# A fused attention and expert block on one core: the router turned round, one tanh and the first weight casts moved

## The chip, the cores and the metric

One core of a Trainium2 chip runs the whole program. The metric is device time in microseconds. The engines of the core each run their own list of instructions, in the order written, and wait for one another through semaphores: TensorE (PE, matmul; its weight loads are shown as PEld), VectorE (DVE), ScalarE (ACT), GpSimd (POOL) and SyncE (SP), which here only starts transfers.

## The reference

Sixteen batches of 256 tokens with 256 features. Layer norm and masked grouped attention (16 query heads, 4 key heads) against a second tensor, then a second layer norm and a feed-forward part. Of that part the change touches the router and what stands beside it:

```python
x1 = x + silu(conv and pointwise product of x)
logits = x1 @ router_w.T + router_b            # 8 experts
top_v, top_i = top_k(logits, 2)
top_w = softmax(top_v)
ye = silu(x1 @ expert_w + expert_b)            # all 8 experts
moe_out = (sum of rw * ye) @ out_w.T + out_b   # rw holds top_w at top_i
h = rmsnorm(x1 + moe_out)
out = h + up(gelu(down(h)))
```

## The kernel before

Products that need full precision are done with three matmuls (`mm3`, L972 to L974): an operand is split into a high part and a rest, and hi*hi, hi*lo and lo*hi are added up in PSUM. The high part is an ACT copy (`..._hi`, L537), the rest a subtraction on DVE or POOL (`..._lo`).

Every engine runs the same pipeline of bodies, b = -1 to 18; b = 4 to 13 is a loop of two bodies per turn, the others are written out. Body b works on four batches at once: `Fr` projects keys and queries of batch b+1, `A` is the attention of batch b, `M1` takes batch b-1 from the attention's output through the convolution to the router, `M2` takes batch b-2 through the experts, the output product, the rms norm (h) and the down product, `M3` finishes batch b-3 (up product, output). No scheduler decides anything: the order on each engine is the order in the source.

On PE the middle of a body reads: scores_T(2), the router, values(1), scores_T(3), values(2), the transposes of h, values(3), the transposes of the next x (xT), the down product. `scores_T(r)` writes transposed scores for two of eight chunks, ACT takes the exponential of each chunk (L533, `exp_chunk`), `values(r)` (L1039) multiplies them with V. values(2) writes the PSUM bank in which the router's logits stand, so it waits for `topi_ready`, the end of DVE's index search in those logits.

The router before: for each half of the tokens the stationary operand is u (the tokens, 128 columns), the moving one the router weights (8 columns); six matmuls and one bias matmul per half, 14 in all. The logits come out with tokens on partitions. DVE then works, in this order: h (L922, waits for POOL's rstd of the rms norm, L474), the largest eight (L929), their indices (L934). POOL subtracts the two largest (top_d), ACT takes a tanh of that between the exponentials of chunks 5 and 6 (L675), POOL makes the expert weights (top_w, hot, rw), then hx (L504) and gl_lo (L507); gl_lo also waits for ACT's gelu copy gl_hi, and PE's up product in the next body waits for gl_lo.

At the start: SP loads x and the masks of all batches; DVE turns the masks into rows (L716 to L724), then does layer norm of batch 0. SP waits for the mask rows (`mask_ready`), stores them, and only behind that come, in its one queue, the biases, the other weights and then x and context of batch 1 (L283, L285). POOL fills constants with memsets. `alive` (L728) needs the masks and a small PE product. The late weights lie in a part of the tile `work`; ACT copies their high part (`w_hi`, two instructions) in body -1 ahead of `xT_hi` of batch 1; DVE subtracts for `w_lo` at the end of body -1 (2064 columns, L949) and of body 0 (4096 columns, the experts, L953).

Of the kernel before, what the change touches and what calls it, by code (L numbers as in the profile page):

```python
# [56 lines left out]
POOL_CONSTS = 11  # L57
# [19 lines left out]
def build(nc, a, out):  # L77
# [11 lines left out]
    with ctx:  # L89
# [5 lines left out]
        def carve(*dims):  # L95
# [96 lines left out]
        u_lo = sb("u_lo", [P, 2, NK, T], F32R)  # L192
        top_v = sb("top_v", [P, NT, 8])
# [36 lines left out]
            u_ready u_hi_ready u_lo_ready rt_mm topv_ready topi_ready topd_ready th_ready rw_step rw_ready  # L230
# [48 lines left out]
        def _(sp):  # L279
# [45 lines left out]
            def bias_stack():  # L325
                sp.wait_ge(S["bias_step"], 4)
                for n in range(3):
                    for row, col, parts, cols in ((B_EXPERTS, BC_EXPERTS, P, NE * D // P), (B_MOE_OUT, BC_MOE_OUT, P, D // P),
                                                  (B_UP, BC_UP, P, D // P), (B_ROUTER, BC_ROUTER, NE, 1)):
                        sp.dma_start(bias_rows[n:n + 1, row:row + parts * cols],  # L330
                                     bias_t[n][0:parts, col:col + cols]).then_inc(S["bias_rows_in"], 16)
# [48 lines left out]
        def _(pool):  # L380
# [20 lines left out]
            const(g.memset(k_stack[MASK_ROW:ST_ROWS], 1.0), 7)  # L401
            const(g.memset(ones_b, 1.0), 8)
            const(g.memset(bias_rows, 0.0), 9)
            const(g.memset(z, 0.0), 10)
            const(g.memset(v_aug[:, :, :, :, DH:DH + 1], 1.0), 11)
            pool.wait_ge(S["id_ready"], 3)

# [14 lines left out]
            def body(b, p):  # L422
# [3 lines left out]
                if isinstance(b, int) and b == -1:  # L426
                    ln1_scale(0)
                if Fr:
# [84 lines left out]
        def _(act):  # L513
# [34 lines left out]
            def body(b, p):  # L548
# [100 lines left out]
                if isinstance(b, int) and b == -1:  # L649

                    act.wait_ge(S["w_in"], 16 * (len(W_SIZES) - 2))
                    copy(w_hi[:, EARLY:MIDDLE], w_late[:, 0:MIDDLE - EARLY], "w_hi_ready")
                    act.wait_ge(S["wx_in"], 16)
                    copy(w_hi[:, MIDDLE:], w_late[:, MIDDLE - EARLY:], "wx_hi_ready")
# [14 lines left out]
                if A:  # L669
                    exp_chunk(b, 4)  # L670
                    exp_chunk(b, 5)
                if M1:
# [3 lines left out]
                if A:  # L676
                    exp_chunk(b, 6)
                    exp_chunk(b, 7)
# [3 lines left out]
                if live(b + 2):  # L682
                    first_hi(b + 2)
                if A:
# [16 lines left out]
        def _(dve):  # L701
# [12 lines left out]

            dve.wait_ge(S["mask_in"], 48)
            v.tensor_copy(key_m, key_m8).then_inc(S["mask_step"], 1)  # L716
            v.tensor_copy(qry_m, qry_m8).then_inc(S["mask_step"], 1)
            link(v.tensor_copy(tok_m.rearrange("p b q -> p (b q)"), tok_m8), "mask_step", 3)
            link(v.tensor_reduce(any_key, key_m, axis=AX.X, op=ALU.max), "mask_step", 4)
            link(v.tensor_scalar(key_pen, key_m, -1.0, -MASKED, ALU.add, ALU.mult), "mask_step", 5)  # L720
            v.tensor_scalar(key_row, key_pen, any_key, None, ALU.mult).then_inc(S["mask_ready"], 1)
            v.tensor_scalar(alive_row, qry_m, any_key, None, ALU.mult).then_inc(S["mask_ready"], 1)
            dve.wait_ge(S["id_ready"], 1)
            link(v.tensor_scalar(any_diag, ident[0:B, 0:B], any_key, None, ALU.mult), "mask_step", 6)  # L724
# [67 lines left out]

            def rope_k_part(n, o):
# [21 lines left out]
            def body(b, p):  # L815
# [99 lines left out]
                if L1:  # L915
                    ln1_stats(b + 2, p)
                if M2:
# [6 lines left out]
                if M1:  # L924
                    wait(dve, "rt_mm", m1 + 1)
                    wait(dve, "topd_ready", m1)
                    settled(dve, "dve_settled")
                    for q in range(NT):
                        v.max(top_v[:, q], g_bank[1][:, q * NE:(q + 1) * NE]).then_inc(S["topv_ready"], 1)  # L929
# [3 lines left out]
                    for q in range(NT):  # L933
                        v.max_index(top_i[:, q], top_v[:, q], g_bank[1][:, q * NE:(q + 1) * NE]).then_inc(S["topi_ready"], 1)  # L934
# [12 lines left out]
                if isinstance(b, int) and b == -1:  # L947
                    dve.wait_ge(S["w_hi_ready"], 1)
                    v.tensor_tensor(w_lo[:, EARLY:MIDDLE], w_late[:, 0:MIDDLE - EARLY],  # L949
                                    w_hi[:, EARLY:MIDDLE].bitcast(F32), ALU.subtract).then_inc(S["w_lo_ready"], 1)  # L950
                if isinstance(b, int) and b == 0:
                    dve.wait_ge(S["wx_hi_ready"], 1)
                    v.tensor_tensor(w_lo[:, MIDDLE:], w_late[:, MIDDLE - EARLY:],  # L953
                                    w_hi[:, MIDDLE:].bitcast(F32), ALU.subtract).then_inc(S["wx_lo_ready"], 1)
# [5 lines left out]
        def _(pe):  # L960
            t = nc.tensor

            pe.wait_ge(S["mask_step"], 6)
# [108 lines left out]
            def body(b, p):  # L1072
# [59 lines left out]
                if M1:  # L1132
                    if isinstance(b, int) and b == 1:
                        pe.wait_ge(S["w_lo_ready"], 1)
                        pe.wait_ge(S["bias_rows_in"], 192)
# [77 lines left out]
                if M1:  # L1213
# [90 lines left out]
```

## Time and profile before

| what | value |
|---|---|
| median of 3 runs | 825.7 us (820.98 to 827.12) |
| the profiled execution | 821.88 us, its span 820.1 us |
| PE busy | 684.5 us (83% of the span) |
| DVE, ACT, POOL busy | 61%, 56%, 32% |
| mean granted PE clock | 0.937 |

Matmuls are pipelined, so a busy PE is not a PE at its peak; a matmul's listed duration is its latency, and the time that one costs in a row of them is the distance from one start to the next. In the views an arrow and a name in square brackets tell how long the engine sat idle before an instruction and what ended that.

### The profile page before, as it was taken

The numbers are of one execution on the slowest core, as the hardware profiler recorded it, in microseconds if no ns is written. First come the engines' busy times: TensorE is split into PE (matmuls) and PEld (weight loads), VectorE is DVE, ScalarE is ACT, GpSimd is POOL, SyncE is SP. The second block draws the span as 40 slices with busy tenths as digits, with TensorE's granted clock in tenths as the row PEclk, the third lists the DMA queues.
The fourth block names the chain that finished last, engine by engine and source line by source line (L and its number), as shares of the span: only waits on it lengthen the run. The fifth ranks groups of instructions, "written<-read, shape, count | busy, mean of one in ns | idle before, by whom it ended". The sixth has DMA issues, their size and how long they took to land.

```text
span 820.1 us, 13783 instructions
## 1 busy us (share of the span) xinstructions
PE 684.5 (83%) x4226; PEld 473.2 (58%) x4226; DVE 501.2 (61%) x1060; ACT 456.7 (56%) x727; POOL 260.1 (32%) x435
## 2 busy tenths in 40 slices
PE   2466689999989898989899898989898998978684
PEld 2323446565747575766666575657666664746453
DVE  6356548475766667585757575775857574653431
ACT  1333365756566665657575656556575756565432
POOL 4221142424234252424242432524242424122301
PEclk9558599999999999999999999999999999999885
DMA  5650313131221202131313122121313030000000
GB/s 177 131 99 15 55 35 54 36 66 36 49 54 38 64 26 44 45 54 34 66 34 63 38 42 59 29 43 42 54 34 66 9 65 11 27 2 14 0 14 13
DMA packets 48802, 37.63 MB, mean 46 GB/s; under 512 B 7840, under 2 KB 39744, under 8 KB 48640
## 3 DMA queue, kind: packets, MB, share of 16 engines
q1 hardware_dynamic: 47408, 36.56, 20.9%
q10 hardware_dynamic: 1360, 0.66, 0.5%
q8 instruction: 17, 0.28, 0.1%
q14 instruction: 17, 0.14, 0.1%
HBM read 16.98 MB, written 4.21 MB: 26 GB/s over the span
## 4 chain that ended last, share of the span: by engine, by line
PE 46%; issue 16%; DVE 13%; POOL 11%; ACT 10%; SPq 1%; ACTq 1%; DMA 1%; POOLq 1%; DVEq 0%
PE e L972 8%; PE e L974 7%; PE e L973 7%; DVE mx L753 5%; PE sc L1007 4%; PE e L977 4%; PE g L1039 3%; ACT work L533 3%; DVE work L894 2%; POOL work L504 2%; PE g L972 2%; POOL hot L495 2%; PE sc L1024 2%; PE g L974 2%; PE g L973 2%
## 5 line engine op out<-in xcount | busy, mean ns | idle before, releaser
L753 DVE TENSOR_REDUCE mx<-sc 128x4 f32<-128x1024 f32 x128 | 153.1, 1219 | 19.8 <-PE sc L1007 19.6
L526 ACT ACTIVATE work<-e 128x512 f32<-128x512 f32 x128 | 74.5, 594 | 106.7 <-PE e L977 106.7
L533 ACT ACTIVATE work<-sc 128x1024 f32<-128x1024 f32 x128 | 124.3, 1028 | 7.4 <-PE sc L1024 6.9
L972 PE MATMUL e<-w_hi,u_hi 128*128 128x512 f32 x256 | 112.6, 440 | 0.0
L1007 PE MATMUL sc<-k_stack,q_stack 97*128 97x256 bf16 x512 | 79.6, 286 | 35.9 <-DVE mx L753 35.7
L974 PE MATMUL e<-w_hi,u_lo 128*128 128x512 f32 x256 | 103.1, 403 | 0.0
L973 PE MATMUL e<-w_lo,u_hi 128*128 128x512 f32 x256 | 102.0, 398 | 0.0
L769 DVE SCALAR_TENSOR_TENSOR work<-work,rw 128x256 f32<-128x256 f32 x224 | 93.9, 483 | 12.7 <-ACT work L526 7.1
L1024 PE MATMUL sc<-q_stack,k_stack 99*128 99x512 bf16 x256 | 72.5, 397 | 23.5 <-ACT work L533 13.6
L1007 PEld LDWEIGHTS sc<-k_stack,q_stack 97*128 97x128 bf16 x512 | 49.8, 102 | 57.1 <-DVE mx L753 43.3
L1039 PE MATMUL g<-work,v_aug 128*32 128x512 f32 x512 | 70.3, 621 | 2.9 <-ACT work L533 2.8
L977 PE MATMUL e<-bias_rows,ones_b 128*128 128x512 bf16 (+1 forms) x192 | 69.6, 362 | 0.0
L745 DVE TENSOR_TENSOR hT_lo<-e,hT_hi 128x512 fp32r<-128x512 f32 x32 | 22.1, 692 | 77.5 <-ACT hT_hi L537 77.5
L456 POOL TENSOR_TENSOR cv_lo<-work,cv_hi 128x512 fp32r<-128x512 f32 x16 | 20.6, 1291 | 131.4 <-ACT cv_hi L537 131.4
L1024 PEld LDWEIGHTS sc<-q_stack,k_stack 99*128 99x128 bf16 x256 | 20.3, 100 | 72.1 <-ACT work L533 43.5
L974 PEld LDWEIGHTS e<-w_hi,u_lo 128*128 128x128 f32 x256 | 48.8, 191 | 11.3
L972 PEld LDWEIGHTS e<-w_hi,u_hi 128*128 128x128 f32 x256 | 49.3, 192 | 6.6
L973 PEld LDWEIGHTS e<-w_lo,u_hi 128*128 128x128 f32 x256 | 49.2, 192 | 6.3
L922 DVE SCALAR_TENSOR_TENSOR work<-e,rstd,norm_w 128x256 f32<-128x256 f32 x32 | 14.0, 480 | 60.1 <-POOL rstd L474 60.1
L461 POOL TENSOR_TENSOR work<-z,work 128x512 f32<-128x512 f32 x16 | 22.5, 1404 | 78.4 <-ACT work L638 78.4
L537 ACT ACTIVATE onT_hi<-g 128x512 fp32r<-128x512 f32 x16 | 9.6, 599 | 58.7 <-PE g L983 58.7
L977 PEld LDWEIGHTS e<-bias_rows,ones_b 128*128 128x128 bf16 x192 | 18.8, 98 | 37.4 <-issue 35.8
(178 smaller groups left out, 1581.6 us busy)
## 6 DMA issues: line engine op xcount, KB each, us to landing
q_stack<-qk_t SPq DMA_DIRECT2D x186, 64.0 KB
xin<-in_x_tok SPq DMA_DIRECT2D x16, 256.0 KB, 3.0
ctxin<-in_ctx_T SPq DMA_DIRECT2D x16, 256.0 KB, 3.2
xres<-in_x_tok SPq DMA_DIRECT2D x16, 256.0 KB, 3.9
out_y<-work SPq DMA_DIRECT2D x16, 256.0 KB, 2.0
k_stack<-qk_t SPq DMA_DIRECT2D x96, 32.0 KB
work<-in_w_experts SPq DMA_DIRECT2D x1, 2048.0 KB, 9.4
rope_q<-in_rope_q SPq DMA_DIRECT2D x1, 512.0 KB, 3.5
```

Source lines behind the costliest of these rows:

```text
L461: g.tensor_tensor(u, z[:, :, 2:T + 2], sp_, ALU.add).then_inc(S["u_ready"], 1)
L526: s.activation(ys[:, e % 4].rearrange("p a d -> p (a d)"), e_bank[e % 2], ACT.Silu).then_inc(S["ys_ready"], 1)
L533: s.activation(probs[:, r % 2, 2 * (c % 2):2 * (c % 2) + 2].rearrange("p g n -> p (g n)"), sc[c % 2], ACT.Exp).then_inc(S["exp_ready"], 1)
L753: v.tensor_reduce(mx[:, q, R * g:R * g + R], sc[(c + 1) % 2].rearrange("p (r n) -> p r n", r=R), axis=AX.X, op=ALU.max).then_inc(S["max_re ...
L769: v.scalar_tensor_tensor(acc[:, q], src, weight, acc[:, q], ALU.mult, ALU.add).then_inc(S["comb_step"], 1)
L972: t.matmul(dst, l_hi, r_hi, start=start, stop=False)
L973: t.matmul(dst, l_hi, r_lo, start=False, stop=False)
L974: return t.matmul(dst, l_lo, r_hi, start=False, stop=stop)
L977: return t.matmul(dst, ones_b, bias_rows[:, at:at + n], start=False, stop=stop)
L1007: last = t.matmul(sc[(c + 1) % 2][:, r * T:(r + 1) * T], q_stack[0:S_ROWS, p, R * g + r, q * P:(q + 1) * P], k_stack[0:S_ROWS, p, g], star ...
L1024: last = t.matmul(sc[c % 2][:, i * 512:(i + 1) * 512], k_stack[0:ST_ROWS, p, g, kt * P:(kt + 1) * P], q_stack[0:ST_ROWS, p, R * g + 2 * ha ...
L1039: last = t.matmul(g_bank[half][32 * g:32 * g + 32], v_aug[:, p, kt, g], probs[:, r % 2, g], start=(kt == 0), stop=(kt == NT - 1))
```

## The change

Five things are done.

1. The router's operands change places: the weights (8 columns) are stationary and the tokens (256 columns) move; six matmuls in all. The logits come out as 8 rows of 256 in PSUM. DVE adds the bias from a column while it copies them into the SBUF tile `logit` (zero in its other rows), and PE turns that with two 128x128 transposes, which stand behind values(1) and ahead of scores_T(3). DVE's bias add stands ahead of h; the search for the largest now waits for the transposes. Three of twelve small bias DMAs on SP go.
2. ACT's tanh stands behind the exponentials of chunks 6 and 7.
3. ACT's copies for `w_hi` stand behind `xT_hi` of batch 1, at the end of body -1.
4. DVE's two subtractions for `w_lo` stand together in the middle of body 0, behind the statistics of batch 2's x.
5. At the start DVE does the statistics of x first, then only what `alive` needs, then `alive` and the high/low split of w_q, then the mask rows, then xn; POOL does the memsets of k_stack, bias_rows, z and logit behind the first rstd.

```diff
+            def later_consts():
+                const(g.memset(k_stack[MASK_ROW:ST_ROWS], 1.0), 9)
+                const(g.memset(bias_rows, 0.0), 10)
+                const(g.memset(z, 0.0), 11)
+                const(g.memset(logit, 0.0), 12)
...
                 if isinstance(b, int) and b == -1:
                     ln1_scale(0)
+                    pool.wait_ge(S["ln1_rstd"], 1)
+                    later_consts()
...
-                if M1:
-                    wait(act, "topd_ready", m1 + 1)
-                    wait(act, "rw_step", 7 * m1)
-                    s.activation(top_th, top_d, ACT.Tanh, scale=0.5).then_inc(S["th_ready"], 1)
                 if A:
                     exp_chunk(b, 6)
                     exp_chunk(b, 7)
+                if M1:
+                    wait(act, "topd_ready", m1 + 1)
+                    wait(act, "rw_step", 7 * m1)
+                    s.activation(top_th, top_d, ACT.Tanh, scale=0.5).then_inc(S["th_ready"], 1)
...
                 if isinstance(b, int) and b == -1:
-                    ln1_stats(0, 0)
                     alive()
+                    mask_rows()
                     ln1_apply(0, 0)
...
+                if M1:
+                    wait(dve, "rt_mm", m1 + 1)
+                    wait(dve, "logit_mm", m1)
+                    v.tensor_scalar(logit[0:NE], g_bank[1][0:NE, 0:T], bias_c[0:NE, BC_ROUTER:BC_ROUTER + 1], None,
+                                    ALU.add).then_inc(S["logit_ready"], 1)
...
                 if M1:
-                    wait(dve, "rt_mm", m1 + 1)
+                    wait(dve, "logit_mm", m1 + 1)
...
-                    for q in range(NT):
-                        at = g_bank[1][:, q * NE:(q + 1) * NE]
-                        for k in range(NK):
-                            mm3(at, u_hi[:, o, k, q * P:(q + 1) * P], u_lo[:, o, k, q * P:(q + 1) * P],
-                                w_k(w_hi, "router")[:, k], w_k(w_lo, "router")[:, k], k == 0, False)
-                        last = bias(at, B_ROUTER, NE)
+                    for k in range(NK):
+                        last = mm3(g_bank[1][0:NE, 0:T], w_k(w_hi, "router")[:, k], w_k(w_lo, "router")[:, k],
+                                   u_hi[:, o, k], u_lo[:, o, k], k == 0, k == NK - 1)
                     last.then_inc(S["rt_mm"], 1)
                 if A:
                     values(b, p, 1)
+                if M1:
+                    wait(pe, "logit_ready", m1 + 1)
+                    for q in range(NT):
+                        last = t.transpose(g_bank[1][:, T + q * P:T + (q + 1) * P], logit[:, q * P:(q + 1) * P], ident)
+                    last.then_inc(S["logit_mm"], 1)
+                if A:
                     scores_T(b, p, 3)
```

On PE, in body 1 (the same in every later body), the router stands between scores_T(2) and values(1). Before:

```order
L1024 MATMUL sc<-q_stack,k_stack 128x512 x4
L972 MATMUL g<-w_hi,u_hi 128x8
L973 MATMUL g<-w_lo,u_hi 128x8
L974 MATMUL g<-w_hi,u_lo 128x8
L972 MATMUL g<-w_hi,u_hi 128x8
L973 MATMUL g<-w_lo,u_hi 128x8
L974 MATMUL g<-w_hi,u_lo 128x8
L977 MATMUL g<-bias_rows,ones_b 128x8
```

These are the first half of the tokens; the same seven follow for the second half, then values(1). Now:

```order
L1037 MATMUL sc<-q_stack,k_stack 128x512 x4
L985 MATMUL g<-u_hi,w_hi 8x256
L986 MATMUL g<-u_lo,w_hi 8x256
L987 MATMUL g<-u_hi,w_lo 8x256
L985 MATMUL g<-u_hi,w_hi 8x256
L986 MATMUL g<-u_lo,w_hi 8x256
L987 MATMUL g<-u_hi,w_lo 8x256
L1052 MATMUL g<-work,v_aug 32x512 x4
L1240 MATMUL g<-ident,logit 128x128 x2
L1037 MATMUL sc<-q_stack,k_stack 128x512 x4
L1052 MATMUL g<-work,v_aug 32x512 x8
```

Fourteen matmuls became six, and two transposes stand between values(1) and scores_T(3).

On DVE, at the start of the program (work is the mask tile here, xn the normed x of batch 0), before:

```order
L716 CAST work<-key_m 16x256
L717 CAST work<-qry_m 16x256
L718 CAST tok_m<-tok_m 128x32
L719 TENSOR_REDUCE any_key<-work 16x1
L720 TENSOR_SCALAR work<-work 16x256
L721 TENSOR_SCALAR key_row<-work,any_key 16x256
L722 TENSOR_SCALAR alive_row<-work,any_key 16x256
L724 TENSOR_SCALAR any_diag<-ident,any_key 16x16
L777 BN_STATS st<-xin 128x6 x2
L783 BN_AGGR mv<-st 128x2 x2
L728 TENSOR_TENSOR alive_tok<-tok_m,e 128x32
L731 TENSOR_TENSOR w_lo<-w_q,w_hi 128x512
```

Then xn follows. Now:

```order
L772 BN_STATS st<-xin 128x6 x2
L778 BN_AGGR mv<-st 128x2 x2
L790 CAST work<-key_m 16x256
L791 TENSOR_REDUCE any_key<-work 16x1
L793 TENSOR_SCALAR any_diag<-ident,any_key 16x16
L794 CAST tok_m<-tok_m 128x32
L723 TENSOR_TENSOR alive_tok<-tok_m,e 128x32
L726 TENSOR_TENSOR w_lo<-w_q,w_hi 128x512
L797 CAST work<-qry_m 16x256
L798 TENSOR_SCALAR work<-work 16x256
L799 TENSOR_SCALAR key_row<-work,any_key 16x256
L800 TENSOR_SCALAR alive_row<-work,any_key 16x256
```

The statistics moved to the front, and the two mask rows, for which SP waits, moved behind alive_tok and the first w_lo; xn still comes last.

On ACT, in body -1, the copies of the late weights stand directly behind the six DMAs of the first query stack before:

```order
L537 ACTIVATE qk_t<-qk_r 128x768
L588 DMA q_stack<-qk_t 8x16x256 x6
L537 ACTIVATE w_hi<-work 128x2064
L537 ACTIVATE w_hi<-work 128x4096
L537 ACTIVATE xT_hi<-g 128x512
```

and now:

```order
L543 ACTIVATE qk_t<-qk_r 128x768
L594 DMA q_stack<-qk_t 8x16x256 x6
L543 ACTIVATE xT_hi<-g 128x512
L543 ACTIVATE w_hi<-work 128x2064
L543 ACTIVATE w_hi<-work 128x4096
```

The copy that the second batch's queries need, xT_hi, changed places with the two long ones.

## Rows read from the trace of the kernel before

**Rows 1.** windows, one body: length, busy us (count) of PE, PEld, DVE, ACT, POOL, granted clock, DMA

```profile
297.00:341.70 44.70, 40.50 (x268) 28.35 (x267) 30.44 (x66) 27.89 (x46) 15.87 (x27) 1.00 0.23 46
```

**Rows 2.** timeline, PE, the router of one body: start, us, engine, line, operation, count

```profile
331.19 0.36 PE L972 MATMUL g<-w_hi,u_hi 128*128 128x8 f32 x1
...
332.79 1.07 PE L1039 MATMUL g<-work,v_aug 128*32 128x512 f32 x8
333.79 1.04 PE L1024 MATMUL sc<-q_stack,k_stack 99*128 99x512 bf16 x4
334.75 1.07 PE L1039 MATMUL g<-work,v_aug 128*32 128x512 f32 x8
```

**Rows 3.** timeline, POOL, DVE and ACT in the same stretch

```profile
332.02 0.70 POOL L474 TENSOR_TENSOR rstd<-ms,minus_half 128x2 f32<-128x2 f32 x1
332.76 0.88 DVE L922 SCALAR_TENSOR_TENSOR work<-e,rstd,norm_w 128x256 f32<-128x256 f32 x2 [3.41 <-POOL rstd L474]
...
334.25 0.17 DVE L934 FIND_INDEX8 top_i<-top_v,g 128x8 uint32<-128x8 f32 x1
...
334.42 0.20 ACT L675 ACTIVATE top_th<-top_d 128x2 f32<-128x2 f32 x1 [1.04 <-POOL top_d L480]
334.59 1.94 ACT L533 ACTIVATE work<-sc 128x1024 f32<-128x1024 f32 x2
```

**Rows 4.** timeline, the end of that body and the next one's first wait on POOL

```profile
336.58 1.06 PE L1039 MATMUL g<-work,v_aug 128*32 128x512 f32 x8 [0.17 <-ACT work L533]
337.68 1.29 POOL L504 TENSOR_TENSOR work<-work,x 128x512 f32<-128x512 f32 x1
...
341.67 0.73 POOL L507 TENSOR_TENSOR gl_lo<-work,gl_hi 128x256 fp32r<-128x256 f32 x1 [2.70 <-ACT gl_hi L537]
...
342.45 0.38 PE L972 MATMUL e<-w_hi,gl_hi 128*128 128x256 f32 x1 [0.36 <-POOL gl_lo L507]
```

**Rows 5.** timeline, the start: memsets on POOL, masks on DVE, SP's queue

```profile
3.48 1.80 POOL L401 MEMSET k_stack<- 3x2048 bf16 x1
...
3.91 1.51 DVE L716 CAST work<-key_m 16x256 f32<-16x256 uint8 x1 [1.82 <-DMA qry_m<-in_qry_mask]
...
5.63 2.29 POOL L403 MEMSET bias_rows<- 128x2568 bf16 x1
5.64 2.31 DVE L718 CAST tok_m<-tok_m 128x32 f32<-128x32 uint8 x1
...
9.38 0.35 SPq L300 DMA_DIRECT2D key_rows<-key_row  x1
...
12.65 0.73 DVE L790 TENSOR_SCALAR xn<-xin,mv,rstd 128x256 f32<-128x256 f32 x2 [1.30 <-POOL rstd L419]
```

**Rows 6.** timeline, the second batch's keys, ACT's weight copy, the second batch's queries

```profile
27.90 2.08 PE L1070 MATMUL e<-ctxin,wk 128*128 128x256 f32 x4 [9.09 <-DMA ctxin<-in_ctx_T]
...
30.46 5.43 ACT L537 ACTIVATE w_hi<-work 128x2064 fp32r<-128x2064 f32 x2 [5.16 <-issue]
...
37.09 2.30 DVE L949 TENSOR_TENSOR w_lo<-work,w_hi 128x2064 fp32r<-128x2064 f32 x1
...
37.22 0.58 PE L972 MATMUL g<-xT_hi,w_hi 128*128 128x256 f32 x1 [4.62 <-DVE xT_lo L745]
```

**Rows 7.** timeline, DVE and PE from the middle of body 0 into body 1

```profile
65.09 0.69 DVE L938 COPY work<-g 128x512 f32<-128x512 f32 x1 [11.94 <-PE g L1039]
...
70.58 4.42 DVE L953 TENSOR_TENSOR w_lo<-work,w_hi 128x4096 fp32r<-128x4096 f32 x1
...
77.65 0.82 PE L983 MATMUL g<-ident,work 128*128 128x128 f32 x4 [4.25 <-DVE work L836]
```

**Rows 8.** timeline, PE: twelve 256-column product matmuls, then the keys' two products at full precision

```profile
320.59 0.36 PE L972 MATMUL g<-cv_hi,w_hi 128*128 128x256 f32 x1
...
321.96 0.28 PE L974 MATMUL g<-cv_hi,w_lo 128*128 128x256 f32 x1
322.08 1.03 PE L1070 MATMUL e<-ctxin,wk 128*128 128x256 f32 x4
```

More of the change, by code:

```diff
@@ L192, in build @@
         u_lo = sb("u_lo", [P, 2, NK, T], F32R)
+        logit = sb("logit", [P, T])
         top_v = sb("top_v", [P, NT, 8])
@@ L400, in _ @@
             const(g.memset(mx_t, 0.0), 6)
[L401 to L405, printed above, removed]
-            pool.wait_ge(S["id_ready"], 3)
+            const(g.memset(ones_b, 1.0), 7)
+            const(g.memset(v_aug[:, :, :, :, DH:DH + 1], 1.0), 8)
+            pool.wait_ge(S["id_ready"], 3)
+            def later_consts():
[3 more added lines that the diff above has]
+                const(g.memset(logit, 0.0), 12)
             def ln1_scale(n):
@@ L648, in body @@
                     copy(flat(cT_hi), e_bank[1], "cT_hi_ready")
[L649 to L654, printed above, removed]
                 if M1:
@@ L671, in body @@
                     exp_chunk(b, 5)
+                if A:
+                    exp_chunk(b, 6)
+                    exp_chunk(b, 7)
                 if M1:
@@ L683, in body @@
                     first_hi(b + 2)
+                if isinstance(b, int) and b == -1:
+                    act.wait_ge(S["w_in"], 16 * (len(W_SIZES) - 2))
+                    copy(w_hi[:, EARLY:MIDDLE], w_late[:, 0:MIDDLE - EARLY], "w_hi_ready")
+                    act.wait_ge(S["wx_in"], 16)
+                    copy(w_hi[:, MIDDLE:], w_late[:, MIDDLE - EARLY:], "wx_hi_ready")
                 if A:
@@ L712, in link @@
                 dve.wait_ge(S[name], value)
[L715 to L724, printed above, removed]
             def alive():
@@ L791, in ln1_apply, with mask_rows @@
                                     ALU.mult).then_inc(S["xn_ready"], 1)
+            ln1_stats(0, 0)
+            dve.wait_ge(S["mask_in"], 48)
+            link(v.tensor_copy(key_m, key_m8), "mask_step", 1)
+            link(v.tensor_reduce(any_key, key_m, axis=AX.X, op=ALU.max), "mask_step", 2)
+            dve.wait_ge(S["id_ready"], 1)
+            link(v.tensor_scalar(any_diag, ident[0:B, 0:B], any_key, None, ALU.mult), "mask_step", 3)
+            link(v.tensor_copy(tok_m.rearrange("p b q -> p (b q)"), tok_m8), "mask_step", 4)
+            def mask_rows():
+                v.tensor_copy(qry_m, qry_m8).then_inc(S["mask_step"], 1)
+                link(v.tensor_scalar(key_pen, key_m, -1.0, -MASKED, ALU.add, ALU.mult), "mask_step", 6)
+                v.tensor_scalar(key_row, key_pen, any_key, None, ALU.mult).then_inc(S["mask_ready"], 1)
+                v.tensor_scalar(alive_row, qry_m, any_key, None, ALU.mult).then_inc(S["mask_ready"], 1)
             def rope_k_part(n, o):
@@ L946, in body @@
                     lo_part(xT_lo, g_bank[0], xT_hi, "xT_hi_ready", b + 2, "xT_lo_ready")
[L947 to L954, printed above, removed]
             pipeline(dve, body)
```

25 lines of the change are left out of this document (15 added, 10 removed).

## The prediction

> **What bounds the kernel now.** I read the busy shares first, then the windows by body, the timeline of one body, and last the timeline of the start. PE is the bound of the steady part: one body takes 44.70 us and PE is busy for 40.50 of it at full clock, DVE for 30.44, ACT 27.89, POOL 15.87 [rows 1]. So an edit counts there if it shortens PE's own list or a wait of PE, and only as far as the next wait allows. The start is another matter: PE waits there for single chains. It sits idle 9.09 us for the context of batch 1, then 4.62 us for the rest xT_lo of batch 1's x, which stands behind 5.43 us of weight copies on ACT [rows 6]; and at the turn from body 0 to body 1 it sits idle 4.25 us because DVE spends 4.42 us on the experts' w_lo ahead of everything that body 1 needs [rows 7].
>
> **The router, per body.** Before, 14 matmuls take from 331.19 to 332.79, 1.60 us [rows 2]. Now six move 256 columns each. The trace has no matmul with 8 stationary columns. Twelve matmuls that move 256 columns take from 320.59 to 322.08, 0.124 us each [rows 8], so six cost 0.75; the other near row is the router itself, 1.60/14 = 0.114, which gives 0.69. I take 0.75: PE gains 0.85 at values(1).
>
> The bias add on DVE: h takes 0.88 us for two pieces of 256 columns out of PSUM, 0.44 each, and DVE has been idle 3.41 us before h [rows 3], so the add finds it free. The last router matmul starts at 331.19 + 0.63, its result is there 0.3 later, the add ends near 332.65. values(1), moved up to 331.94, lasts 1.00 us (332.79 to 333.79 before) and so covers the add until 332.94, with 0.3 to spare. Without that cover each 0.1 of lateness would cost 0.1 per body, since scores_T(3) and all behind it stand behind PE's wait. The two transposes: four of them take 0.82 at a low clock with the last one's latency in it [rows 7]; between 0.2 and 0.4 for two, I take 0.2. scores_T(3) starts at 333.14 instead of 333.79, a gain of 0.65.
>
> That gain does not go through. values(2) also waits for DVE's index search, which ends at 334.25 + 0.17 = 334.42, and DVE reaches the search behind h, which starts when POOL's rstd ends (332.02 + 0.70) [rows 3]. Nothing in this chain depends on the router. values(2) started at 334.75 [rows 2]; it can now start at about 334.5. Gain there: 0.2 to 0.25, I take 0.2. From there two paths. values(3) had waited another 0.17 us for the exponential of chunk 7 [rows 4]. The exponentials of chunks 6 and 7 waited behind the tanh, which itself sat 1.04 us waiting for top_d [rows 3]; with scores_T(3) earlier and the tanh behind them they start near 333.8 and end near 335.7, so this 0.17 goes too: 0.37 at values(3). Behind it come xT, ACT's copies and the gelu, which releases gl_lo, so gl_lo gains 0.37 as well. PE's own list gains 0.2 and the 0.36 for which it waited at the up product [rows 4], 0.56 together. The smaller of the two sets the body: 0.35. Fifteen bodies have both attention and router (b = 1 to 15): 15 x 0.35 = 5.3 us. The ends are 0 (the search slips by the 0.25 that it has) and 0.65 per body (the search follows after all), 0 to 9.8 us.
>
> **The tanh.** It starts about 1.25 us later (335.7 against 334.42), and with it POOL's expert weights, then hx, which ended at 337.68 + 1.29 = 338.97 and now ends near 340.2. POOL had been idle 2.70 us before gl_lo at 341.67 [rows 4]; gl_lo is now wanted at 341.3. So 1.1 us of cover is left and I cost it at nothing; beyond that cover each 0.1 costs 0.1 per body.
>
> **The start.** DVE's first mask cast began at 3.91, when the masks were in [rows 5]; x was issued before them, so I let its statistics begin there too. From the end of tok_m's cast (5.64 + 2.31 = 7.95) to xn at 12.65 the chain took 4.70 us [rows 5]; without the mask rows in it I estimate 3.3 us, which puts the first rstd near 7.2. There POOL begins its long memsets: 1.80 and 2.29 us [rows 5], then z and logit. At the same time DVE comes to the mask rows and, behind them, xn. Rows show what such a meeting costs: tok_m's cast took 2.31 us beside the memset of 2.29 and ended with it, and key_m's took 1.51 and ended just after the memset of 1.80 had [rows 5]. So the cast of qry_m waits until 9.05. If the next step, a scalar operation from SBUF to SBUF, sits out the second memset as well, it ends at 11.5, the rows at 12.3, and xn starts at 12.3, a gain of only 0.35; SP, which started on the rows at 9.38, is 2.9 us late. If it does not, the rows are done near 10.15: SP is 0.8 late, xn 2.5 early. No row has a scalar operation beside a long memset; I take the first, since the two casts went that way.
>
> The Trainium skill, page "SBUF — State Buffer", section "Who interferes with whom", says that VectorE's copy, cast and tensor_scalar in a two-port mode and GpSimd exclude each other for a whole instruction, whoever starts first. The casts' rows agree; for tensor_scalar no row of before shows it. By the rule the sum is the 12.0 us below, by casts alone it would be 14.1.
>
> What it means behind SP: in its queue stand the row stores, the biases, all late weights, then x and context of batch 1. The context released PE's keys at 27.90 [rows 6] and now does at 30.8. In before, batch 1's queries could have started at 37.22 - 4.62 = 32.60 but for xT_lo. ACT's copies no longer stand ahead of xT_hi, so they start at 32.60 + 2.9 = 35.5, a gain of 1.7 (with SP only 0.8 late: 33.4, a gain of 3.8). DVE's w_lo of 2.30 us, at 37.09 [rows 6], no longer stands ahead of the rope of batch 1's keys, which had ended after the queries; this gives the maxima of body 0 another 0.8. Part one: 2.5 us, ends 0 and 4.6. The copies on ACT run in the wait for POOL's next sum; if that cover failed, up to 5.43 would come back.
>
> **Body 0 into body 1.** Both subtractions, 2.30 + 4.42 = 6.7 us, now run where DVE sat idle 11.94 us before it could copy the output [rows 7]: hidden. Without them body 1 begins with its rope at once and the 4.25 us of PE's wait go [rows 7]. Part two: 4.2 us. What releases PE next is hidden under this wait, so by estimate the ends are 3 and 5. The three DMAs less on SP release nothing that is waited for: nothing.
>
> **Sum.** 2.5 + 4.2 + 5.3 = 12.0 us. On the profiled execution's own 821.88 us that is 809.9. That execution is 3.8 below the median of the three runs; the median of all four times is 823.8, and 823.8 - 12.0 = 811.8. I predict 812.
>
> **Rivals.**
> - Everything on PE passes through. The search is not the next wait but h's chain has slack that I do not see: 0.65 per body, and the scalar step meets no lock. 9.8 + 4.6 + 4.2 = 18.6: 805. For it: PE is the bound. Against it: the search ended only 0.33 before values(2) started.
> - The waits are replaced, not removed. SP is late by 4.6 us or more, so the context alone holds the queries at 37.22, and the search slips with the transposes it now waits for. What stays is part two, 4.2: 819.6. For it: 18 issues of SP stand between the mask rows and batch 1's x, and the search has 0.25 us. Against it: a delay of 2.9 by the rows.
> - Slower: the new shape does not run at the 256-column price. Its nearest bad row is the keys' product, two products in 1.03 us at full clock, 0.51 each [rows 8]; six of those are 3.1 us instead of 1.60, and PE is 1.7 later at values(2) in 15 bodies: 25 us lost, 6.7 won, 842. It decides from about 0.31 us a matmul (six in 1.85, then the 6.7 of the start are eaten). Against it: the operands keep the type that ran at 0.114 and 0.124.
>
> **Chances.** The measurement of this kernel tells about 1% from no change, 8.2 us. Forecast (gain 9 to 15): 0.60. All of PE (15 to 20): 0.16. Waits replaced (2 to 8): 0.20. Slower: 0.04. Faster by over 1%: 0.76, within 1%: 0.20, slower: 0.04. Range: from 804, just past the second case, to 820, the third case's own value; what lies outside is the slower case and the tails of the two, near 0.15. Of the forecast alone: 808 to 815.
>
> **What would show it.** PE from the first router matmul to values(1) 0.75 us; no wait of PE before the two transposes; values(2) starting within 0.1 of the end of the index search, with the search 1.66 after h starts, as now (334.42 - 332.76). No exponential waiting behind the tanh; POOL still idle about 1 us before gl_lo. In the loop a body of 44.3. At the start a scalar mask step of about 2 us beside the bias_rows memset, SP's first row store near 12.3, keys of batch 1 near 30.8, their queries near 35.5, and no wait of 4 us on PE between body 0 and 1. The prediction is wrong if hx ends after gl_hi, if PE waits for the bias add, or if SP's delay outgrows the 4.62 us that it is set against.

## The result, and the profile after

The changed kernel takes 814.16 us (median of 4 runs, 812.92 to 816.32) against 825.59 us (median of 4 beside it, 820.98 to 827.12): ratio 0.987, 95% interval 0.9842 to 0.9899, so 1.3% faster and 11.4 us. Timed once more later it gave 814.14 us. Its profiled execution took 812.92 us, its span 810.0 us, granted clock 0.945.

**One body.** The windows view of one body in the middle of the loop, from one start of gl_lo to the next, in the columns of [rows 1], first before, then after:

```profile
297.01:341.67 44.66, 40.46 (x267) 28.31 (x266) 30.40 (x66) 27.84 (x46) 15.84 (x26) 1.00 0.23 46
```

```profile
290.50:334.95 44.45, 40.03 (x258) 27.48 (x260) 30.86 (x68) 27.83 (x46) 15.72 (x27) 1.00 0.22 46
```

PE's work fell by 0.43 us (the window of [rows 1] is 0.04 us longer, hence its 40.50), the body only by 0.20, from 44.65 to 44.45 in most bodies of the loop. About half of what PE saved is waited away. The timeline of PE shows where; these rows answer [rows 2] and the first of [rows 4]:

```profile
324.67 0.47 PE L985 MATMUL g<-u_hi,w_hi 128*8 128x256 f32 x1
324.98 0.28 PE L986 MATMUL g<-u_lo,w_hi 128*8 128x256 f32 x1
...
325.63 1.06 PE L1052 MATMUL g<-work,v_aug 128*32 128x512 f32 x8
326.63 0.44 PE L1240 MATMUL g<-ident,logit 128*128 128x128 f32 x2
326.90 1.03 PE L1037 MATMUL sc<-q_stack,k_stack 99*128 99x512 bf16 x4
328.28 1.07 PE L1052 MATMUL g<-work,v_aug 128*32 128x512 f32 x8 [0.34 <-DVE top_i L955]
...
329.86 1.06 PE L1052 MATMUL g<-work,v_aug 128*32 128x512 f32 x8
```

The router's share until values(1) is 0.96 us instead of 1.60. But values(2) now waits for the index search. Counted from the first router matmul it starts at 3.61 us; before it was 3.56. What the others do in that stretch (the rows that answer [rows 3]; POOL's rows also [rows 4]):

```profile
325.74 0.47 DVE L936 TENSOR_SCALAR logit<-g,bias_c 8x256 f32<-8x256 f32 x1 [2.92 <-PE g L987]
326.24 0.88 DVE L943 SCALAR_TENSOR_TENSOR work<-e,rstd,norm_w 128x256 f32<-128x256 f32 x2
327.26 0.25 DVE L950 MAX8 top_v<-g 128x8 f32<-128x8 f32 x2
...
327.97 0.17 DVE L955 FIND_INDEX8 top_i<-top_v,g 128x8 uint32<-128x8 f32 x1
...
327.62 1.94 ACT L539 ACTIVATE work<-sc 128x1024 f32<-128x1024 f32 x2 [0.76 <-PE sc L1037]
329.44 0.20 ACT L678 ACTIVATE top_th<-top_d 128x2 f32<-128x2 f32 x1
...
334.95 0.73 POOL L513 TENSOR_TENSOR gl_lo<-work,gl_hi 128x256 fp32r<-128x256 f32 x1 [1.20 <-ACT gl_hi L543]
```

h starts 1.57 us behind the first router matmul, as before. The maxima of the logits (MAX8) follow h's start by 1.02 us instead of 0.80: they wait for the transposes, which end at 327.07. In the kernel before they stand here in the timeline of DVE:

```profile
333.56 0.23 DVE L929 MAX8 top_v<-g 128x8 f32<-128x8 f32 x2
```

So the search ends 1.90 us behind h's start instead of 1.66.

**The start.** DVE, POOL and SP in the timeline, the rows that answer [rows 5]:

```profile
6.88 0.28 DVE L797 CAST work<-qry_m 16x256 f32<-16x256 uint8 x1
7.08 1.96 DVE L798 TENSOR_SCALAR work<-work 16x256 f32<-16x256 f32 x1
9.08 2.29 DVE L799 TENSOR_SCALAR key_row<-work,any_key 16x256 bf16<-16x256 f32 x1
...
11.90 0.92 DVE L785 TENSOR_SCALAR xn<-xin,mv,rstd 128x256 f32<-128x256 f32 x2
...
7.07 1.83 POOL L407 MEMSET k_stack<- 3x2048 bf16 x1
8.96 2.27 POOL L408 MEMSET bias_rows<- 128x2568 bf16 x1
...
12.00 0.35 SPq L301 DMA_DIRECT2D key_rows<-key_row  x1
```

Two scalar steps last about as long as the memsets beside them and end with them, and the mask rows reach SP at 12.00 us instead of 9.38.

PE, ACT's queue, DVE and POOL from there into body 1, the rows that answer [rows 6, 7]:

```profile
30.78 2.08 PE L1083 MATMUL e<-ctxin,wk 128*128 128x256 f32 x4 [11.88 <-DMA ctxin<-in_ctx_T]
...
35.76 0.39 PE L985 MATMUL g<-xT_hi,w_hi 128*128 128x256 f32 x1 [0.51 <-DVE xT_lo L740]
...
39.74 1.03 PE L1020 MATMUL sc<-k_stack,q_stack 97*128 97x256 bf16 x8 [2.30 <-DMA k_stack<-qk_t]
...
55.69 1.89 PE L1037 MATMUL sc<-q_stack,k_stack 99*128 99x512 bf16 x4 [3.19 <-DMA q_stack<-mT]
...
71.97 0.66 PE L996 MATMUL g<-ident,work 128*128 128x128 f32 x4
...
51.18 0.68 ACTq L638 DMA_DIRECT2D q_stack<-mT  x1
...
51.25 2.27 DVE L928 TENSOR_TENSOR w_lo<-work,w_hi 128x2064 fp32r<-128x2064 f32 x1
53.44 4.42 DVE L931 TENSOR_TENSOR w_lo<-work,w_hi 128x4096 fp32r<-128x4096 f32 x1
...
51.55 2.02 POOL L417 TENSOR_SCALAR ve<-mv 128x2 f32<-128x2 f32 x1 [6.19 <-DVE mv L778]
53.66 4.77 POOL L419 TENSOR_TENSOR pw<-ve,minus_half 128x2 f32<-128x2 f32 x1
```

The wait of 4.25 us ahead of the transposes of body 1 is gone: they start at 71.97 instead of 77.65. The queries of batch 1 start 1.46 us earlier, but scores(0) then waits for a transfer into k_stack, and scores_T(0) for the maxima's transfer (mT). In the kernel before the corresponding instructions stand here in the timeline of PE and of ACT's queue (not among the rows above):

```profile
39.96 1.30 PE L1007 MATMUL sc<-k_stack,q_stack 97*128 97x256 bf16 x8
...
53.03 0.68 ACTq L632 DMA_DIRECT2D q_stack<-mT  x1
...
55.89 1.89 PE L1024 MATMUL sc<-q_stack,k_stack 99*128 99x512 bf16 x4 [1.55 <-DMA q_stack<-mT]
```

The maxima of the scores (mx), out of which mT is made, show how much came through the first transfer. DVE's timeline, first before, then after:

```profile
42.23 9.41 DVE L753 TENSOR_REDUCE mx<-sc 128x4 f32<-128x1024 f32 x8
```

```profile
40.38 9.42 DVE L748 TENSOR_REDUCE mx<-sc 128x4 f32<-128x1024 f32 x8 [1.54 <-PE sc L1020]
```

Before, DVE came to them straight from its own list; now it is free earlier and waits 1.54 us for scores(0), which waits for the transfer. So 1.85 us were won at these maxima and until the issue of mT (53.03 to 51.18), and 0.20 was left behind it: from that issue to scores_T(0) it took 4.51 us instead of 2.86.

**Where the time went**, between the two profiled executions, in us:

| stretch | before | after | gain |
|---|---|---|---|
| start to scores_T(0) | 55.89 | 55.69 | 0.20 |
| from there to the transposes in body 1 | 21.76 | 16.28 | 5.48 |
| from there to the first gl_lo (two bodies) | 85.60 | 85.21 | 0.39 |
| the next eleven bodies | 493.01 | 488.92 | 4.09 |
| the last four bodies | 157.74 | 157.86 | -0.12 |

The 4.09 is 2.0 from bodies shorter by 0.20 us (0.07 to 0.21 each) and 2.1 from two bodies of the kernel before that took 45.62 and 45.76 us instead of 44.65; the section on the hardware says what these are. The changed kernel profiled again (e9) has two such bodies too (45.42 and 45.41), so these 2.1 us belong to the two executions and not to the change.

### The profile page after: what moved, and what is told of

Same layout as the page of the kernel before. It is cut to its first block, busy times and chain, and to the rows that moved or that the text cites. A ratio compares the mean times of both kernels' runs of the same rounds, so it can differ in the third digit from the quotient of the medians.

```text
span 810.0 us, 13590 instructions
## 1 busy us (share of the span) xinstructions
PE 673.7 (83%) x4099; PEld 457.6 (56%) x4130; DVE 511.1 (63%) x1076; ACT 456.0 (56%) x727; POOL 265.7 (33%) x436
## 4 chain that ended last, share of the span: by engine, by line
PE 50%; issue 13%; DVE 11%; ACT 11%; POOL 8%; SPq 1%; DMA 1%; ACTq 0%; POOLq 0%; DVEq 0%
PE e L985 8%; PE e L987 7%; PE e L986 7%; DVE mx L748 5%; ACT work L539 5%; PE sc L1020 4%; PE g L1052 4%; PE sc L1037 4%; PE e L990 3%; PE g L985 3%; DVE work L903 2%; PE g L987 2%; PE g L986 2%; PE g L996 2%; POOL work L510 2%
## 5 line engine op out<-in xcount | busy, mean ns | idle before, releaser
L990 PE MATMUL e<-bias_rows,ones_b 128*128 128x512 bf16 (+1 forms) x161 | 57.2, 355 | 0.0
L477 POOL TENSOR_SCALAR ms<-ssum 128x2 f32<-128x2 f32 x16 | 3.1, 193 | 108.5 <-ACT work L667 108.5
```

The source lines that it names most:

```text
L990: return t.matmul(dst, ones_b, bias_rows[:, at:at + n], start=False, stop=stop)
```

## The experiments

My theory from the two traces: the router's gain on PE is stopped at values(2), since the search now waits for the transposes; the 0.20 us come from the tanh's place; the moves of w_lo carry the start, and the rest of the start's gain is lost at the two transfers. The rival for the body: the router gives the 0.20 and the tanh nothing. The rival for the start: its new order carries it.

In the table scores(0) is its start in the profiled execution, "body" an undisturbed body of the loop.

| kernel | median us (lowest to highest, runs) | ratio to before, interval | scores(0) | body |
|---|---|---|---|---|
| changed | 814.16 (812.92 to 816.32, 4) | 0.9842 to 0.9899 | 39.74 | 44.45 |
| e9, the same again | 814.14 (813.0 to 815.19, 4) | 0.9841 to 0.9903 | 39.34 | 44.45 |
| e1, router only | 824.43 (821.68 to 825.57, 10) | 0.9968 to 1.0004 | 42.54 | 44.65 |
| e2, tanh only | 823.44 (821.06 to 825.44, 10) | 0.9963 to 0.9996 | 40.08 | 44.57 |
| e3, casts only | 820.3 (812.42 to 824.58, 10) | 0.9895 to 0.9957 | 41.07 | 44.64 |
| e11, w_lo only | 820.56 (814.72 to 823.15, 5) | 0.9909 to 0.9948 | 40.06 | 44.64 |
| e10, changed with old casts | 817.59 (816.08 to 817.8, 4) | 0.9873 to 0.9909 | 40.75 | 44.45 |
| e4, changed with old start order | 811.9 (809.69 to 819.06, 4) | 0.9807 to 0.9918 | 36.65 | 44.45 |
| e12, the same again | 815.41 (809.38 to 817.95, 4) | 0.9802 to 0.989 | 42.45 | 44.46 |
| e5, changed with later memsets | 809.37 (806.46 to 812.22, 4) | 0.9771 to 0.9855 | 36.70 | 44.45 |
| e6, changed with logits copied out | 812.7 (809.7 to 814.25, 4) | 0.981 to 0.9887 | 38.14 | 44.21 |
| e8, e6 with old start order | 814.27 (814.02 to 814.54, 4) | 0.9842 to 0.9899 | 42.46 | 44.20 |
| e7, e5 and e6 together | 806.24 (801.45 to 807.55, 4) | 0.9709 to 0.979 | 35.03 | 44.19 |

**The router alone.** The kernel before with the first of the five edits:

```diff
-                            mm3(at, u_hi[:, o, k, q * P:(q + 1) * P], u_lo[:, o, k, q * P:(q + 1) * P],
-                                w_k(w_hi, "router")[:, k], w_k(w_lo, "router")[:, k], k == 0, False)
...
+                        last = mm3(g_bank[1][0:NE, 0:T], w_k(w_hi, "router")[:, k], w_k(w_lo, "router")[:, k],
+                                   u_hi[:, o, k], u_lo[:, o, k], k == 0, k == NK - 1)
```

> The kernel before with the router's edit alone (weights loaded, tokens moving, bias added, logits turned); start order, weight casts and tanh as before. Theory T (the .85 us of TensorE is eaten because values(2) waits for VectorE's index search, which ends .24 us later after the router's start once the logits are transposed first, and tanh still stands before exps 6 and 7, which then also start later): a body of attention and expert, end of gl_lo to end of gl_lo, lasts 44.65 to 45.0 us, so 0 to 0.35 longer, and the time is 0 to 5 us above that of the kernel before. Rival R (the router's shorter PE time is where the .20 us per body of the changed kernel came from): a body lasts 44.45 us and the time is about 3 us below the kernel before.

The body stayed at 44.65 us, and the time is not told apart from before. The timeline of ACT, from a body in which the first router matmul is at 331.33:

```profile
334.56 0.20 ACT L677 ACTIVATE top_th<-top_d 128x2 f32<-128x2 f32 x1 [1.04 <-POOL top_d L482]
334.73 1.94 ACT L535 ACTIVATE work<-sc 128x1024 f32<-128x1024 f32 x2
```

The exponentials of chunks 6 and 7 start 3.40 us behind the first router matmul, exactly as before (331.19 to 334.59), since the tanh ahead of them waits for top_d; values(3), at 336.73, is 5.40 behind it, before 5.39. With the tanh in its old place the shorter router is worth nothing. The rival for the body falls.

**The tanh alone.** The kernel before with the second edit:

```diff
-                    s.activation(top_th, top_d, ACT.Tanh, scale=0.5).then_inc(S["th_ready"], 1)
                 if A:
                     exp_chunk(b, 6)
                     exp_chunk(b, 7)
+                    s.activation(top_th, top_d, ACT.Tanh, scale=0.5).then_inc(S["th_ready"], 1)
```

> The kernel before with tanh moved behind the last exponential, alone. Theory T: values(3) no longer waits for exp 7 behind tanh, a body lasts 44.4 to 44.5 us (the .15 to .25 that values(3) waits in the kernel before), time about 2.5 us below the kernel before. Rival R (tanh's place is worth nothing): a body of 44.65 us, time within 1 us of the kernel before.

44.57 us, 0.08 less, where 0.15 to 0.25 was expected. The wait of 0.17 at values(3) went, but the exponentials now wait for scores_T(3), which the long router holds back. Timeline of ACT, in a body whose router starts at 331.34:

```profile
334.66 1.94 ACT L533 ACTIVATE work<-sc 128x1024 f32<-128x1024 f32 x2 [1.13 <-PE sc L1024]
```

Alone 0 and 0.08, together (in the changed kernel) 0.20: each edit takes away a wait that lies right behind the other's. The tanh's move lets the exponentials follow scores_T(3), the router's brings scores_T(3) earlier. So the theory that the tanh's place gives the 0.20 falls as well.

**The logits copied out.** The changed kernel; values(2) waits for a copy of the 16 logit columns, from which the maxima and the search then read, instead of the search:

```diff
+                    v.tensor_copy(lg, g_bank[1][:, T:2 * T].rearrange("p (q n) -> p q n", q=NT)[:, :, 0:NE]).then_inc(S["lg_ready"], 1)
...
-                    wait(pe, "topi_ready", 2 * b)
+                    wait(pe, "lg_ready", b)
```

> The changed kernel, with the 16 logit columns copied from PSUM to SBUF by one VectorE instruction, from which the maxima and the index search read, so that values(2) waits for that copy and no longer for the search. Theory T (the .34 us wait of values(2) on the search is where the rest of the router's gain went): that wait is gone, values(3) is then held by exp 7 at most, a body lasts 44.1 to 44.3 us instead of 44.45, and the time is 2 to 4 us below the changed kernel, but for the start. Rival U (what is won at values(2) is lost again at values(3) or at the down product): the wait goes, the body stays at 44.4 to 44.5 us. Rival V (the copy makes the maxima and so top_d, tanh and the hot rows later, and the gl_lo stays where it was because of hx): a body of 44.45 us or more with GpSimd ending hx later.

Timeline of DVE and PE:

```profile
323.58 0.17 DVE L949 COPY lg<-g 128x16 f32<-128x16 f32 x1
...
324.33 1.07 PE L1056 MATMUL g<-work,v_aug 128*32 128x512 f32 x8
```

values(2) waits no longer and the body is 44.21 us, 0.24 less. So the search was the wait that held the rest of the router's gain, as the theory says. The time is 1.4 us below the changed kernel's, less than 0.24 a body would give and less than the 2 to 4 expected, and the two intervals overlap. In the profiled execution the last two gaps between gl_lo took 38.09 and 35.61 us, against 36.29 and 33.87 in the changed kernel, at a granted clock of 0.69 from 770 us on against 0.80. e9, the changed kernel again, has 37.74 and 33.52 there, so this end differs from execution to execution, for a reason that stays open.

**The casts.** Three kernels: both casts moved in the kernel before (e3), only the subtractions (e11), and the changed kernel with both put back (e10). The edit of e11, which e3 has too and e10 undoes; the new place is behind the statistics of batch 2's x, the old one the end of the body:

```diff
+                if isinstance(b, int) and b == 0:
+                    dve.wait_ge(S["w_hi_ready"], 1)
...
+                                    w_hi[:, EARLY:MIDDLE].bitcast(F32), ALU.subtract).then_inc(S["w_lo_ready"], 1)
...
+                                    w_hi[:, MIDDLE:].bitcast(F32), ALU.subtract).then_inc(S["wx_lo_ready"], 1)
...
-                if isinstance(b, int) and b == -1:
-                    dve.wait_ge(S["w_hi_ready"], 1)
...
-                                    w_hi[:, EARLY:MIDDLE].bitcast(F32), ALU.subtract).then_inc(S["w_lo_ready"], 1)
-                if isinstance(b, int) and b == 0:
-                    dve.wait_ge(S["wx_hi_ready"], 1)
...
-                                    w_hi[:, MIDDLE:].bitcast(F32), ALU.subtract).then_inc(S["wx_lo_ready"], 1)
```

> The kernel before with the two moves of the first bodies' weight casts alone (attention's w_hi behind xT_hi and the experts' w_lo into body 0's attention); router, tanh and start as before. Theory T: the 4.25 us PE wait between body 0 and body 1 goes and the clock of that stretch rises earlier, so the transposes of body 1 start 5 to 6 us earlier than in the kernel before (77.65 us), bodies last 44.65 us as before, and the time is 5 to 6 us below the kernel before. Rival R (the start's reordering carries it): under 4 us.

> The kernel before with the w_lo subtractions moved into body 0's attention, and all else as before, the w_hi casts too. Theory: this move alone shortens the stretch from scores_T(0) to the transposes of body 0's experts from 21.8 to 16.3 us, while scores_T(0) itself starts where it did in the kernel before, 55 to 58 us; time 818 to 822 us. Rival (it needs the w_hi move too): stretch above 20 us, time within 2 us of the kernel before.

> The changed kernel with both weight casts back where they were (attention's w_hi ahead of xT_hi, both w_lo behind the keys' and behind body 0's last products); start order, router and tanh as changed. Theory T: the stretch from scores_T(0) to the transposes of body 0's experts grows back from 16.3 to about 21.7 us, the 4 us wait between body 0 and body 1 is there again, bodies of 44.45 us stay; time 817 to 821 us. Rival (the start order carries most of the gain): 816 us or less.

From scores_T(0) to the transposes in body 1 it takes 21.76 us before, 16.63 in e3, 16.20 in e11 (55.45 to 71.65) and 20.34 in e10 (55.11 to 75.45). The wait is the same one, there and back; timeline of PE in e10:

```profile
75.45 1.11 PE L997 MATMUL g<-ident,work 128*128 128x128 f32 x4 [4.26 <-DVE work L845]
```

The subtractions' move alone brings 5 us (e11), and with the w_hi move beside it (e3) no more. That move did what it was to do: in e3 the queries of batch 1 start at 32.91 instead of 37.22. Then scores(0) waits 5.23 us for the transfer into k_stack. Putting the casts back costs 3.4 us, less than the 5; the new start order seems to win some of it otherwise, and these medians don't settle how much.

**The order of the start.** The changed kernel with POOL's memsets, the masks and SP's rows in the old order, profiled and timed twice:

```diff
-                    pool.wait_ge(S["ln1_rstd"], 1)
-                    later_consts()
...
+                    ln1_stats(0, 0)
                     alive()
-                    mask_rows()
```

> The changed kernel with the order of the start (GpSimd's memsets, SyncE's row stores) put back as in the kernel before; router, tanh and the weight casts as changed. Theory T: the three mask rows on VectorE no longer stand beside the memsets, SyncE's first row store is at 9.4 us instead of 12.0, keys(1) at 27.9 instead of 30.8; the time is 0 to 3 us below the changed kernel if this reaches the end, 0 if the mT transfer decides values(0). Rival R (the changed start order gains by itself): 1 us or more above the changed kernel.

> The changed kernel with the old order of the start once more, to see how far its start scatters. Theory S (with the old order the landing of the first keys' transfers scatters by some 5 us from one execution to the next): scores(0) starts anywhere from 36.6 to 42.5 us, five runs of one kernel spread over 5 us or more, and their median lies between 811 and 816 us. Rival (the earlier start of 36.65 us belongs to this kernel): scores(0) at 36 to 37.5 us again, time 809 to 813 us.

The same kernel, two executions, timeline of PE; first e4, then e12:

```profile
33.92 0.58 PE L978 MATMUL g<-xT_hi,w_hi 128*128 128x256 f32 x1
...
36.65 1.21 PE L1013 MATMUL sc<-k_stack,q_stack 97*128 97x256 bf16 x8
```

```profile
32.95 0.58 PE L978 MATMUL g<-xT_hi,w_hi 128*128 128x256 f32 x1
...
42.45 1.87 PE L1013 MATMUL sc<-k_stack,q_stack 97*128 97x256 bf16 x8 [6.57 <-DMA k_stack<-qk_t]
```

The queries are a microsecond earlier in e12 and scores(0) 5.8 later; the two executions took 810.98 and 817.95 us. With the old order the transfer lands now early, now late: over the four profiles that have it with the w_hi copies moved (e3, e4, e8, e12) scores(0) lies between 36.65 and 42.46, over the three with the new one (changed, e9, e6) between 38.14 and 39.74. The eight times of e4 and e12 run from 809.38 to 819.06, their median is 813.3; those of the changed kernel and e9 from 812.92 to 816.32, median 814.1. In these runs the new order's times lie closer together; but the four of e8, below, which has the old order too, are within 0.52 us of one another, so that it makes the start steadier is not fully shown. No gain in the median can be shown.

**The memsets later.** The changed kernel, with POOL's memsets waiting until DVE has written the mask rows:

```diff
                     pool.wait_ge(S["ln1_rstd"], 1)
+                    pool.wait_ge(S["mask_ready"], 2)
                     later_consts()
```

> The changed kernel, with GpSimd's memsets at the start waiting until VectorE has written the two mask rows. Theory L (the three mask instructions were held by the memsets beside them, key_pen 1.96 us and key_row 2.29 us in the changed kernel): key_pen, key_row and alive_row take under 0.5 us each, SyncE's first row store is at 8 to 9 us instead of 12.0, and keys(1) starts at 27 to 28 us instead of 30.8; the end of the first gl_lo moves from 157.2 to 153 to 156 us, and the time is 1 to 4 us below the changed kernel. Rival (the slow start comes from the rows' transfers themselves, not from the memsets): SyncE's first store earlier, but keys(1) and the first gl_lo where they were, within 1 us.

Timeline of DVE, POOL and SP's queue:

```profile
6.96 0.27 DVE L799 TENSOR_SCALAR work<-work 16x256 f32<-16x256 f32 x1
7.26 0.34 DVE L800 TENSOR_SCALAR key_row<-work,any_key 16x256 bf16<-16x256 f32 x1
...
7.79 2.43 DVE L786 TENSOR_SCALAR xn<-xin,mv,rstd 128x256 f32<-128x256 f32 x2
...
7.99 2.09 POOL L407 MEMSET k_stack<- 3x2048 bf16 x1 [1.10 <-DVE alive_row L801]
...
7.89 0.35 SPq L301 DMA_DIRECT2D key_rows<-key_row  x1
```

The mask steps take 0.27 and 0.34 us instead of 1.96 and 2.29, SP starts at 7.89 instead of 12.00, the keys of batch 1 at 26.46 instead of 30.78. Now xn stands beside a memset (2.43 us), and still ends earlier than in the changed kernel. The time is 4.8 us below the changed kernel's (1 to 4 were expected), and all four runs lie below the lowest of the changed kernel's eight. In the profiled executions the first gl_lo comes 3.34 us earlier (153.84 against 157.18).

**Together.** Both edits in one kernel (e7), and the copied logits with the old start order (e8):

> The changed kernel with both the later memsets and the logits copied out, as a version that may beat all the others. Theory: the two gains are apart from each other, so the first gl_lo ends at 152 to 155 us, the bodies last 44.2 us, and the time is 804 to 808 us. Rival (the start of the run with later memsets was a lucky one): first gl_lo at 156 us or later, time 809 to 812 us.

> The changed kernel with both the old order of the start and the logits copied out, as a version that may beat the changed one. Theory T with L: the first gl_lo ends at 152 to 154 us as with the old start order alone, bodies of 44.1 to 44.3 us, time 806 to 810 us. Rivals: bodies of 44.45 us and a time of 810 to 813 us.

> The changed kernel itself once more, beside its variants on the same chip: 813 to 816 us, a first gl_lo that ends between 156 and 158.5 us, bodies of 44.45 us. If its first gl_lo lies at 153 us here, the start of the variants differs from it by chance only, and the theory on the order of the start falls.

e7 takes 806.24 us, ratio 0.975: 8 us below the changed kernel, and the fastest of all. e8 has the same short bodies, but scores(0) at 42.46, where PE waits 6.58 us for the transfer into k_stack, and its first gl_lo at 160.23. It takes 814.27 us instead of the 806 to 810 expected: late, but not by its bodies, as the rival had it, but by the transfer. The repeat of the changed kernel started at 39.34 instead of 39.74, so the starts of e5 and e7, at 36.70 and 35.03, are not its scatter.

## Why the prediction was right, and where its steps were not

The time was right: 12.0 us forecast, 11.4 measured, 812 against 814.16. The terms were not. In the profiled pair the 2.5, 4.2 and 5.3 us (spans 10.1 us apart) came out as 0.2, 5.5 and about 2.5, and some 2 came from single drops of the clock in the execution of before, which the prediction had not counted. That the sum fits is luck in part: two terms were too large by 2.3 and 2.8 us, one was too small by 1.3, and the drops added 2; the medians lie 11.4 us apart where the two profiled executions lie 9.0 apart (821.88 and 812.92).

- **The router on PE.** "Six cost 0.75": 0.96. The distance from one to the next is 0.11, as the rows said, but the first one keeps PE for 0.31 and values(1) begins 0.20 behind the last. The transposes take 0.27 for an assumed 0.2. So scores_T(3) gained 0.37 and not 0.65.
- **The bias add.** Right: PE doesn't wait ahead of the transposes, and h starts where it did.
- **The search, the step that failed.** "Nothing in this chain depends on the router": the search reads what the transposes write, and these stand behind values(1). The forecast left it at 1.66 us behind h's start; it is 1.90. It was near the lower end of the forecast, "the search slips by the 0.25 that it has". values(2) gained nothing, and e6 shows that this wait, 0.34 us, was worth 0.24 a body.
- **The exponentials.** Right that they no longer wait behind the tanh; values(3) gains 0.20 of the 0.37, as PE's own list now holds it. e1 and e2 show that neither edit does it alone.
- **The body.** 0.20 instead of 0.35, so about 2.5 us instead of 5.3 over the program.
- **The tanh.** Right: POOL is idle 1.20 us ahead of gl_lo; 1.1 was the cover that was left.
- **The locks at the start.** Right in their number, wrong in the instructions: the cast of qry_m came just ahead of the memset, and the scalar steps behind it were held twice, 1.96 and 2.29 us. SP's store at 12.00 (12.3 forecast), xn at 11.90 (12.3), the keys at 30.78 (30.8), the queries at 35.76 (35.5). The rule of the Trainium skill, page "SBUF — State Buffer", section "Who interferes with whom", by which tensor_scalar can take part in that lock, agrees with these rows and with e5, where the same steps take 0.27 and 0.34. Having only the casts held was priced at 2.1 us (14.1 less 12.0); e5, where the mask steps are free though xn meets a memset, gained 4.8.
- **Part one.** The chain was followed to the queries and the maxima, and there it held (1.46 and 1.85 us for 1.7 and 2.5). It left out two transfers, into k_stack between the two and of mT behind them. The first held the maxima for 1.54 us, and scatters by some 6 between executions of one kernel (e4, e12); the second took 1.65 longer than before, and 0.20 was left.
- **Part two.** The wait went as forecast, 4.25 us. The other 1.2 of the 5.48 lie ahead of it: from scores_T(0) to PE's product sc<-ident,work, which ends some 2 us before that wait begins, it took 14.57 us before (70.46) and 13.43 after (69.12). In e10, where the wait is back, it is 13.15, so this is not the subtractions' doing. The windows of 60 to 64 us, first before, then after, then e10, differ in the granted clock (third last number) and in the DMA share behind it:

```profile
60.00:64.00 4.00, 4.00 (x16) 0.76 (x20) 0.00 (x0) 2.19 (x4) 0.00 (x0) 0.50 0.77 141
```

```profile
60.00:64.00 4.00, 4.00 (x22) 0.60 (x14) 0.25 (x1) 2.56 (x3) 0.00 (x0) 0.78 0.00 0
```

```profile
60.00:64.00 4.00, 3.94 (x28) 0.74 (x23) 1.11 (x3) 2.82 (x4) 0.00 (x0) 0.94 0.64 127
```

  PE is busy in nearly all of each. The shorter the stretch, the higher the clock; the transfers don't order the three in that way. That the clock is the whole of the 1.2 is argued, not shown.
- **The rival "waits replaced"** was half right: the search slips with the transposes, and part one came to almost nothing, but by the two transfers and not by SP, which was 2.62 us late and not 4.6. It fails since router and tanh together still give 0.20 a body.

## What to carry to other kernels

When a product is turned round, follow the result to its last reader: a transpose that stands late in PE's list hands its place to everything that reads the result, and the engine's saved time ends at the first wait on that reader. Two small edits on neighbouring waits can be worth nothing alone and something together, so price them as a pair. At the start of a program look past the compute chain to the small transfers behind it, and keep scalar steps on VectorE away from GpSimd's long memsets: that was worth 4.8 us here, against about 2.5 from router and tanh together.

## What the runs showed of the hardware

- **Small operations of POOL beside DVE's subtractions.** In body 0 POOL's ve and pw (256 elements each) took 2.02 and 4.77 us beside the two w_lo subtractions of 2.27 and 4.42; in the loop they take 0.19 and 0.69. In e4, e5 and e12 they did the same (2.02 and 4.76 to 4.77). It cost nothing here: pw ends at 58.43, and DVE takes up batch 2's x only at 64.36, behind a wait for PE. By the Trainium skill, page "SBUF — State Buffer", section "Who interferes with whom", an operation of VectorE with two inputs in SBUF contends with one of GpSimd that reads SBUF; the rows agree.
- **Single drops of PE's clock.** In some bodies the granted clock falls from 2.4 to 1.2 GHz for 3.4 us, at the end of the 2.0 us that PE waits for DVE's maxima of the scores or up to 1.5 us behind it, and the body is 0.9 to 1.2 us longer. The windows view of one in e12 (behind it the column reads 1.00 again):

```profile
582.00:584.00 2.00, 2.00 (x8) 0.99 (x7) 1.92 (x5) 0.40 (x1) 0.00 (x0) 0.56 0.00 0
584.00:586.00 2.00, 2.00 (x12) 2.00 (x12) 2.00 (x6) 0.45 (x2) 0.00 (x0) 0.58 0.01 3
```

  Among the eleven bodies from the first gl_lo on the profiled executions had none (changed, e5) to four (e3). Why one body drops and the next, with the same instructions, does not, stays open.
- **A transfer that lands 5 to 10 us behind its issue.** From the issue of the last piece of k_stack to scores(0) it took at most 4.96 us in e4 (issue at 31.69, no wait) and 9.84 in e8 (32.62). Other transfers share the DMA engines there: at 28 to 32 us they are 64% busy in e4 and 66% in e8, from 32 to 40 us 43 and 25% in e4 and 72 and 70% in e8. What decides between the two was not found. The transfer of mT scatters as well: from its issue to scores_T(0) it is 2.66 us in e7 and 4.53 in e3.
